# A stream kept in one SBUF array from the first block's end to the last stage, and one reordered stage behind the attention

### What is the reference?

```python
# B, C, L = 4 images, 64 channels, 56*56 = 3136 tokens; T = B*L = 12544; CH = 448 tokens; layernorm has no gain or bias
h = tokens(x)
h = layernorm(h + mamba_block(h))        # its residuals and its MLP end in close_block
h = layernorm(h + experts_ref(h))        # experts; the norm is the front of norm_qkv
h = layernorm(h + attention_ref(h))      # norm_qkv, attention, and the stages behind it
h = layernorm(h + router_ffn(h))         # finish; router_ffn adds h once more
...
def experts_ref(xf):                     # 8 experts, the most probable one is taken
    H = gelu(xf @ W1 + b1)
    probs = softmax(H @ Wg + bg)
    ...
    out = out + where(assign == e, probs[:, e:e + 1] * (H @ Wd[e] + bd[e]), 0.0)

def attention_ref(x):                    # 8 heads of 8 channels
    q, k, v = (qkv[0] * SCALE, qkv[1], qkv[2])
    attn = softmax(einsum('bhqd,bhkd->bhqk', q, k) + block_mask(N))
    return einsum('bhqk,bhkd->bhqd', attn, v)

def router_ffn(x):
    weights = x @ wr + br                # one number per token
    ...                                  # the upper half of the tokens goes through an MLP
    return processed + x
```

### What does the change do?

One array keep, 128 partitions by 6272 float32, is allocated ahead of close_block and lives to the end. close_block, experts, norm_qkv, the stage behind the attention and finish read and update it in place, unit by unit; a1, t2, a2, t3 and a3 are no longer stored or loaded. In the attention POOL adds the four strips in four steps (two of them move the upper partitions down) and stores one sum per block. add_attention and the norm behind it become one stage, after_attention, in which the units of both run staggered. The diff, cut to its core:

```diff
-        m2, t1 = m.sb("m2", [128, NU, CH]), m.sb("t1", [128, NU, CH])
-        hid, a1 = m.sb("hid", [128, 2, 2, 2, CH]), m.sb("a1", [128, 4, CH])
+        m2, keep = m.sb("m2", [128, NU, CH]), A["keep"]
+        hid = m.sb("hid", [128, 2, 2, 2, CH])
...
-                dve.wait_ge(out[u % 4], 32 * (u // 4))
-                dve.tensor_tensor(a1[:, u % 4, :], ps[:, CEN[u % 3], 0:CH], rstd[:, u % RW, :],
+                dve.tensor_tensor(keep[:, unit_of(u)], ps[:, CEN[u % 3], 0:CH], rstd[:, u % RW, :],
                                   ALU.mult).then_inc(a1_done.sem, 1)
...
-            for u in range(NU):
-                a1_done.wait(pool, u)
-                for s in range(2):
-                    pool.dma_start(A["a1"][:, s * HALF_T + u * CH:s * HALF_T + u * CH + CH],
-                                   a1[C * s:C * s + C, u % 4, :]).then_inc(out[u % 4], 16)
-            for i in range(4):
-                pool.wait_ge(out[i], 32 * len(range(i, NU, 4)))
+            hs_done.wait(pool, NU - 1)
...
-                    pe.wait_ge(x_in[g % 3], 32 * (g // 3 + 1))
...
-                        mm = pe.matmul(ps_h[:, s, 0:CH], w1[half, 128 * i:128 * i + 128], x[half, g % 3, p, :],
+                        mm = pe.matmul(ps_h[:, s, 0:CH], w1[half, 128 * i:128 * i + 128], keep[half, unit_of(2 * g + p)],
...
-                    dve.wait_ge(out[g % 2], 32 * (g // 2))
-                    cols = slice(TT * blocks[n][0], TT * blocks[n][-1] + TT)
-                    dve.tensor_tensor(t2[:, g % 2, cols], ps_t[:, 0:TT * len(blocks[n])],
-                                      x[:, g % 3, :, :].rearrange("c p t -> c (p t)")[:, cols], ALU.add).then_inc(added.sem, 1)
...
+                    at = g * HALF_G + TT * blocks[n][0]
+                    cols = slice(at, at + TT * len(blocks[n]))
+                    dve.tensor_tensor(keep[:, cols], ps_t[:, 0:TT * len(blocks[n])], keep[:, cols],
+                                      ALU.add).then_inc(added.sem, 1)
...
-                    pe.wait_ge(x_in[n % RX], 32 * (n // RX + 1))
                     a2_done.wait_free(pe, n, 2)
-                    pe.matmul(ps_cen[n % 2][:, 0:CH], center[:], x[:, n % RX, :], start=True, stop=True).then_inc(cen_mm.sem, 1)
+                    pe.matmul(ps_cen[n % 2][:, 0:CH], center[:], keep[:, unit_of(n)], start=True, stop=True).then_inc(cen_mm.sem, 1)
...
-                    a2_done.wait(pool, n)
-                    for s in range(2):
-                        pool.dma_start(A["a2"][:, columns(n, s)], a2[C * s:C * s + C, i, j * CH:j * CH + CH]).then_inc(a2_out, 16)
-                if n >= 4:
-                    store(pool, n - 4, 1, k_out)
-            pool.wait_ge(a2_out, 16 * 2 * N)
+            for n in range(N):
+                store(pool, n, 1, k_out)
...
-                        act.wait_ge(out[bank], (it + (p + dh) // 2) * (64 * NJ) + 64 * ((h * NJ + c) // 2))
+                        halved.wait_free(act, n * NJ + (dh * NJ + c))
...
-                    for k in range(4):
-                        pool.dma_start(A["att"][bass.ds(n * 4 + k, 1), :, c * CH:c * CH + CH].rearrange("g r t -> (g r) t"),
-                                       o4[32 * k:32 * k + HD + 1, bank, :]).then_inc(out[bank], 16)
+                    summed.wait_free(pool, n * NJ + c)
+                    pool.tensor_tensor(low[:, bank, :], o4[64:128, bank, :], one[64:128, :].broadcast_to([64, CH]), ALU.mult).then_inc(lowered.sem, 1)
+                    lowered.wait(pool, 2 * (n * NJ + c))
+                    pool.tensor_tensor(o2[:, bank, :], o4[0:64, bank, :], low[:, bank, :], ALU.add).then_inc(halved.sem, 1)
+                    halved.wait(pool, n * NJ + c)
+                    pool.tensor_tensor(low[0:32, bank, :], o2[32:64, bank, :], one[32:64, :].broadcast_to([32, CH]), ALU.mult).then_inc(lowered.sem, 1)
+                    lowered.wait(pool, 2 * (n * NJ + c) + 1)
+                    pool.wait_ge(out[bank], it * (16 * NJ) + 16 * ((p * NJ + c) // 2))
+                    pool.tensor_tensor(o1[:, bank, :], o2[0:32, bank, :], low[0:32, bank, :], ALU.add).then_inc(summed.sem, 1)
+                    summed.wait(pool, n * NJ + c)
+                    pool.dma_start(A["att"][bass.ds(n, 1), :, c * CH:c * CH + CH].rearrange("g r t -> (g r) t"),
+                                   o1[0:HD + 1, bank, :]).then_inc(out[bank], 16)
...
+def after_attention(nc, sems, A):
+    R, N, RO, RW = HEADS * (HD + 1), 2 * NJ, 3, 3
+    with ExitStack() as ctx:
+        m = Place(nc, "rest", ctx, sems)
+        pick = m.sb("pick", [R, 2, C])
...
+        o, keep = m.sb("o", [R, RO, 2, CH]), A["keep"]
+        ld, rec, y, t3 = (m.sb(n, [128, RW, CH]) for n in ("ld", "rec", "y", "t3"))
...
+        block = ctx.enter_context(nc.Block())
+        weights = [(pick, "c_pick"), (center, "c_center"), (mean, "c_mean"), (eps, "c_eps"), (wr, "wr"), (br, "br"), (bv, "b_v")]
...
+        @block.sync
+        def _(sp):
+            for t, a in weights:
+                sp.dma_start(t[:], A[a]).then_inc(w_in, 16)
+            for n in range(N):
+                i, j = divmod(n, NJ)
+                num_mm.wait_free(sp, n, RO)
+                den_mm.wait_free(sp, n, RO)
+                for s in range(2):
+                    rows = A["att"][(i + 2 * s) * HEADS:(i + 2 * s) * HEADS + HEADS].rearrange("n r t -> (n r) t")
+                    sp.dma_start(o[:, n % RO, s, :], rows[:, j * CH:j * CH + CH]).then_inc(o_in[n % RO], 16)
+        @block.tensor
+        def _(pe):
...
+            pe.wait_ge(w_in, NW)
+            for n in range(N + 5):
+                if 3 <= n < N + 3:
+                    u = n - 3
+                    squares.wait(pe, u)
+                    lns.wait_free(pe, u, 1)
+                    pe.matmul(ps_var[:, 0:CH], mean[:], sq[:, u % RW, :], start=True, stop=True).then_inc(var_mm.sem, 1)
+                if n < N:
+                    pe.wait_ge(o_in[n % RO], 32 * (n // RO + 1))
+                    for kind, ps, used, mm in ((1, ps_den, lds, den_mm), (0, ps_num, quots, num_mm)):
+                        used.wait_free(pe, n, 2)
+                        for s in range(2):
+                            mult = pe.matmul(ps[n % 2][C * s:C * s + C, 0:CH], pick[:, kind, :], o[:, n % RO, s, :],
+                                             start=True, stop=True, tile_position=(0, C * s))
+                        mult.then_inc(mm.sem, 1)
+                if 2 <= n < N + 2:
+                    u = n - 2
+                    added.wait(pe, u)
+                    a3_done.wait_free(pe, u, 2)
+                    pe.matmul(ps_cen[u % 2][:, 0:CH], center[:], t3[:, u % RW, :], start=True, stop=True).then_inc(cen_mm.sem, 1)
+                if n >= 5:
+                    u = n - 5
+                    a3_done.wait(pe, u)
+                    w_read.wait_free(pe, u, 1)
+                    pe.matmul(ps_w[:, 0:CH], wr[:], keep[:, unit_of(u)], start=True, stop=True).then_inc(w_mm.sem, 1)
+        @block.scalar
+        def _(act):
...
+            act.preload_act_table_set("natural_log_exp_and_others")
+            act.wait_ge(w_in, NW)
+            for n in range(N + 3):
+                if n >= 3:
+                    u = n - 3
+                    var_mm.wait(act, u)
+                    rstds.wait_free(act, u, RW)
+                    act.activation(ln[:, u % RW, :], ps_var[:, 0:CH], ACT.Ln, bias=eps[:]).then_inc(lns.sem, 1)
+                if n < N:
+                    den_mm.wait(act, n)
+                    recs.wait_free(act, n, RW)
+                    act.activation(ld[:, n % RW, :], ps_den[n % 2][:, 0:CH], ACT.Ln).then_inc(lds.sem, 1)
+                if n >= 3:
+                    u = n - 3
+                    lns.wait(act, u)
+                    a3_done.wait_free(act, u, RW)
+                    act.activation(rstd[:, u % RW, :], ln[:, u % RW, :], ACT.Exp, scale=-0.5).then_inc(rstds.sem, 1)
+                if n < N:
+                    lds.wait(act, n)
+                    quots.wait_free(act, n, RW)
+                    act.activation(rec[:, n % RW, :], ld[:, n % RW, :], ACT.Exp, scale=-1.0).then_inc(recs.sem, 1)
+                if 2 <= n < N + 2:
+                    u = n - 2
+                    cen_mm.wait(act, u)
+                    var_mm.wait_free(act, u, RW)
+                    act.activation(sq[:, u % RW, :], ps_cen[u % 2][:, 0:CH], ACT.Square).then_inc(squares.sem, 1)
+        @block.vector
+        def _(dve):
...
+            dve.wait_ge(w_in, NW)
+            for n in range(N + 6):
+                if n >= 6:
+                    u = n - 6
+                    w_mm.wait(dve, u)
+                    dve.wait_ge(w_out[u % 2], 16 * (u // 2))
+                    dve.tensor_scalar(w_row[:, u % 2, :], ps_w[0:2, 0:CH], br[:], None, ALU.add).then_inc(w_read.sem, 1)
+                if 3 <= n < N + 3:
+                    u = n - 3
+                    rstds.wait(dve, u)
+                    squares.wait(dve, u)
+                    added.wait(dve, u)
```

(150 more changed lines are left out.)

77 lines of the change are left out of this document (20 added, 57 removed).

### What does the profiler show before the change?

How to read it: one execution, slowest core, us unless ns; L and a number is a source line. 1 busy time by engine, 2 the same in 40 slices (tenths; PEclk the granted TensorE clock), 3 DMA queues, 4 the chain that set the end, 5 groups by cost and what they waited for, 6 DMA issues and landing times. The chain is left out here.

```text
span 5251.4 us, 87349 instructions
## 1 busy us (share of the span) xinstructions
PE 4126.8 (79%) x24000; PEld 1258.1 (24%) x24000; DVE 3885.0 (74%) x4475; ACT 3108.8 (59%) x6262; POOL 1939.9 (37%) x1916
## 2 busy tenths in 40 slices
PE   4957577777777765986399999999999999999657
PEld 1223111111111122442022222222222222222222
DVE  2458799999999941663688888888888888887124
ACT  2457455555555546214077777777777777787434
POOL 0022699999999931002011111111111111111131
PEclk9978666676666677996599999999999999999888
DMA  5247211111111031004411111111111111110342
GB/s 115 86 151 237 77 43 37 34 43 43 42 43 40 31 80 45 21 19 113 100 46 47 46 40 38 44 47 47 47 42 37 42 47 47 45 45 21 93 121 55
DMA packets 205338, 315.08 MB, mean 60 GB/s; under 512 B 77760, under 2 KB 168746, under 8 KB 204394
## 3 DMA queue, kind: packets, MB, share of 16 engines
q1 hardware_dynamic: 149254, 215.90, 14.6%
q0 software_dynamic: 53280, 93.29, 6.4%
q10 hardware_dynamic: 2372, 0.60, 0.1%
HBM read 200.38 MB, written 108.34 MB: 59 GB/s over the span
## 5 line engine op out<-in xcount | busy, mean ns | idle before, releaser
L1912 DVE TENSOR_REDUCE sb_att_pm<-att_ps_m 128x2 f32<-128x784 f32 (+10 forms) x1920 | 1873.9, 1027 | 388.0 <-PE att_ps_m L1871 330.5
L1894 ACT ACTIVATE sb_att_prob<-att_ps_s 128x448 f32<-128x448 f32 (+5 forms) x3744 | 1701.1, 535 | 595.0 <-PE att_ps_s L1842 515.2
L1937 POOL DMA_DIRECT2D mid_att<-sb_att_o x896 | 448.2, 501 | 1959.2 <-ACT sb_att_o L1901 1830.8
L1842 PE MATMUL att_ps_s<-sb_att_qb,sb_att_kb 64*128 64x448 bf16 (+5 forms) x3744 | 926.5, 355 | 135.6 <-ACT sb_att_prob L1894 55.5
L1857 PE MATMUL att_ps_o<-sb_att_prob,sb_att_vh 128*32 128x448 f32 (+5 forms) x7488 | 1002.8, 541 | 0.0
L914 DVE TENSOR_TENSOR_SCAN sb_scan_h<-scan_ps_dt,sb_scan_last,sb_scan_drive 128x448 f32<-128x448 f32 x896 | 963.8, 1131 | 0.6 <-ACT scan_ps_dt L878 0.6
L946 POOL TENSOR_TENSOR sb_scan_ch<-sb_scan_h,sb_scan_mid 128x896 f32<-128x896 f32 x448 | 920.0, 2074 | 0.4
L878 ACT ACTIVATE scan_ps_dt<-scan_ps_dt,sb_scan_a_neg 128x448 f32<-128x448 f32 x896 | 506.8, 604 | 568.0 <-PE scan_ps_dt L852 567.7
L1871 PE MATMUL att_ps_m<-sb_att_kb,sb_att_qb 64*128 64x392 bf16 (+10 forms) x3840 | 618.9, 353 | 151.3 <-DVE sb_att_pm L1912 84.8
L852 PE MATMUL scan_ps_dt<-sb_scan_dtq,sb_scan_sel 96*128 96x448 bf16 x896 | 349.9, 486 | 231.2 <-DVE sb_scan_h L914 230.4
L1842 PEld LDWEIGHTS att_ps_s<-sb_att_qb,sb_att_kb 64*128 64x128 bf16 x3744 | 275.9, 93 | 981.8 <-ACT sb_att_prob L1894 869.1
(11 more groups left out here) (270 smaller groups left out, 3639.8 us busy)
## 6 DMA issues: line engine op xcount, KB each, us to landing
sb_att_qb<-mid_q_rows SPq DMA_DIRECT2D x768, 49.0 KB
sb_scan_mid<-mid_mamba SPq DMA_DIRECT2D x28, 896.0 KB
mid_mamba<-sb_inp_res POOLq DMA_DIRECT2D x28, 672.0 KB, 6.1
mid_dt_parts<-sb_inp_parts POOLq DMA_DIRECT2D x28, 672.0 KB, 6.4
sb_att_kb<-mid_k_rows SPq DMA_DIRECT2D x128, 147.0 KB
mid_att<-sb_att_o POOLq DMA_DIRECT2D x896, 15.8 KB, 2.1
sb_norm_o<-mid_att SPq DMA_DIRECT2D x84, 168.0 KB
sb_att_kb<-mid_k_rows SPq DMA_DIRECT2D x128, 98.0 KB
```

Source lines behind the costliest of these rows:

```text
L1842: mult = pe.matmul(ps_s[s][:, live:CH], kb2[rows, p, k0:k0 + KT], qb2[rows, p, q0 + live:q0 + CH], start=True, stop=lo >= hi)
L1894: act.activation(prob[:, s, kt % 4, live:CH], ps_s[slot(p, tile, NT, NS)[0]][:, live:CH], ACT.Exp).then_inc(exps.sem, 1)
L1912: dve.tensor_reduce(pm[:, h, t, 2 * k:2 * k + 2], ps_m[s][:, :, 0:w], AX_X, ALU.max).then_inc(max_read.sem, 1)
L1937: pool.dma_start(A["att"][bass.ds(n * 4 + k, 1), :, c * CH:c * CH + CH].rearrange("g r t -> (g r) t"), o4[32 * k:32 * k + HD + 1, bank, :] ...
```

### How long did it take before?

| what | before |
|---|---|
| time, median of three runs | 5259.49 us |
| time of the profiled execution | 5253.04 us |
| span of the profile | 5251.4 us |
| TensorE (PE) busy | 4126.8 us, 79% |
| VectorE (DVE) busy | 3885.0 us, 74% |
| ScalarE (ACT) busy | 3108.8 us, 59% |
| GpSimd (POOL) busy | 1939.9 us, 37% |
| DMA | 315.08 MB, mean 60 GB/s |
| granted TensorE clock, mean | 0.851 |

### What happened to the run time?

Change in run time: -2.4%.

The kernel takes 5131.67 us (median of four runs, 5124.75 to 5141.01) against 5260.77 us before: a ratio of 0.9758, 95% interval 0.9744 to 0.9772, or 129 us less. It lies in the predicted range, 21 us under the predicted 5153 us. The profiled execution took 5124.75 us, with a span of 5123.0 us and a mean granted clock of 0.852.

The account below looks back on a forecast made before the run. The prediction took waiting on DMA to bound the part behind the attention. It summed 5259 us less 97 (behind the attention) and 12 (three boundaries up front), plus 3 (POOL's tail), to 5153 us, range 5115 to 5195.

Parts of the forecast that it names:

- POOL's tail: Behind the attention's last block: POOL's longer tail, with its added operations, costs 3 us.
- the length of the new stage: Stage behind the attention: units 60 us, filling and emptying 15, clock 8; 83 us in place of 180.
- The 4.3 us per unit: New stage, TensorE: three full matmuls and two column-split pairs take 3.9 us, with hand-overs 4.3 us per unit.
- the 8 us for a clock below full: New stage: a clock below full adds some 8 us.
- Filling (at half clock as well) and emptying: New stage: filling and emptying it take 15 us.
- The fourteen units, put at 60 us: New stage: fourteen units on all 128 partitions, at 4.3 us each, take 60 us.
- waiting on DMA: Behind the attention: the time goes to waiting on DMA; add_attention's matmuls wait 48.3 us for loads.
- The gap of almost 9 us per round: Old add_attention: each of the seven rounds opens with almost 9 us in which nothing arrives.
- 97 us saved behind the attention: Behind the attention: the new stage takes 83 us in place of 180, saving 97.
- the two stages last about 180 us after the first logarithm: Old add_attention and norm: from the first logarithm at 4932.29 us, with the norm still running at 5110.97, about 180 us.
- 12 us at three boundaries up front: Ahead of the attention: loads of x and waits for stored a1, t2 and a2 fall away, saving 12 us together.
- the stretch of 187 us: Attention, as a risk: POOL's traffic stretches the 1873.9 us of reductions by a tenth, adding 187 us, to about 5340 us.

Follow-up runs that it names:

- the run cut in two: The kernel after, with after_attention cut into an add stage and a norm stage behind each other, both on keep: 5145.98 us, ratio 0.9783.
- both edits: The kernel before, with POOL's sum of the four strips and two buffers for each of add_attention's loads: 5191.8 us, ratio 0.9862.

### Why was the prediction right, and where its terms were off?

**The main cause.** The kernel won because add_attention had loaded and worked in turns, and because it summed four partial sums per block with matmuls. A load could only start when its single buffer came free, which the kernel before shows once per round:

```profile
4927.33 12.33 PE L2041 MATMUL norm_ps<-sb_norm_o,sb_norm_pick 96*128 96x448 f32 x24 [15.58 <-DMA sb_norm_x<-mid_a]
4939.19 0.67 DVE L2075 SCALAR_TENSOR_TENSOR sb_norm_t<-sb_norm_y,sb_norm_bv,sb_norm_x 64x448 f32<-64x448 f32 x1
4940.02 1.32 SPq L2029 DMA_DIRECT2D sb_norm_o<-mid_att  x3
4945.18 11.94 PE L2041 MATMUL norm_ps<-sb_norm_o,sb_norm_pick 96*128 96x448 f32 x24 [5.52 <-DMA sb_norm_x<-mid_a]
```

TensorE ends a round's 24 matmul records, VectorE's addition frees the buffer at 4939.86, the next load is issued at 4940.02, and TensorE has waited 5.52 us when it starts again. The six waits between the seven rounds are 32.7 us. In the kernel before, a second buffer for each load alone made the kernel 5216.57 us and cut this stage from 132.2 to 94.0 us; POOL's sum of the four strips alone gave 5231.59 us and 91.2 us; both together gave 5191.8 us and 57.2 us. That is 75 of the 117.5 us won behind the attention, and 75 of the 128.4 us between the two spans. By the traces these 75 us are nearly all in two places: the waits between the rounds (32.7 us to none) and the matmuls, a third as many (82.7 us to 42.2). The rest of the 117.5 us is read from the lengths of stages, and of its parts the fusing alone was tried by itself: wide units on the kept array with a ring of three loads bring 9 more in this part (57.2 to 48.4), the norm without loads and stores of the stream 22 (76.6 to 54.6), fusing the two 12 (103.0 to 91.2). The forecast of 5153 us was 21 us too high mainly because it counted 20.5 us too little as saved behind the attention and 12 too little ahead of it; POOL's tail, 4.8 us longer than forecast, took a part of that back.

**Right, in part by luck: the length of the new stage, put at 83 us from its first logarithm.** It was 83.5 us (4919.68 to 5003.13). The 4.3 us per unit forecast at full clock were 4.25 us, and the 8 us for a clock below full were 8.3: three gaps between units of 7.48, 7.47 and 6.15 us in place of 4.25. Two other terms missed by 8 us each and cancelled. Filling (at half clock as well) and emptying, put at 15 us, took 23.4 (14.4 to the first unit's result at 4934.12, 9.0 behind the start of the last at 4994.16). The fourteen units, put at 60 us, took 51.7 without the clock's part: thirteen gaps lie between fourteen results, and the last three were 2.8 to 3.6 us. The 4.3 us rested on one matmul of 448 columns taking 0.75 us and on a pair of column halves costing little more. With the clock at 2.4 GHz the pair's four records span 0.92 to 0.97 us, the two records of one full matmul 0.92 to 1.02 us. The Trainium skill, "TensorEngine Tiling (Array Packing)", section Overview, gives up to twofold speed for a dimension of at most 64; this trace agrees.

**Half right: "waiting on DMA" as what bounds the old stage.** The wait was there, but it was one of turns and not of bandwidth. The gap of almost 9 us per round that the prediction took for loads was ScalarE's; TensorE waited 5.2 to 5.6 us of each round for loads, and the rest of the gap was the round's first matmuls. With the fourfold read put back into the new kernel, DMA moved 209 GB/s and TensorE had no wait in the steady part; the kernel took 5137.28 us, 6 us more, which is within the noise, and the stage 7.3 us more. The Trainium skill, "Trainium Kernel Development and Optimization", section Best Practices, says to double-buffer so that DMA overlaps compute; the 132.2 to 94.0 us of the second buffer agree.

**Wrong in size: 97 us saved behind the attention; it was 117.5.** The step that failed is "the two stages last about 180 us after the first logarithm". The prediction ended them at ScalarE's last operation, 5110.97 us. VectorE worked to 5114.50, the last store was issued and landed after that, and finish started only at 5129.72: 197 us. The new stage ends 4.1 us after VectorE's last operation (4999.06 to 5003.13), the old one 15.2: its store issues went on for another 7.7 us, to 5122.21. The wait ahead of the first logarithm fell as well, from 11.2 to 7.7 us.

**Wrong in size: 12 us at three boundaries up front; they were 24.0.** The prediction priced the loads at a stage's start, whose waits are mostly for weights, and too little the stores at its end. With the stores of a1 and t2 put back alone, VectorE stood 7.50 us between close_block and experts in place of 1.49, and 6.8 in place of 0.8 behind experts: the two waits for stores alone are 12.0 us. The other 12.0 us lie inside the stages (2.4 in close_block, 3.1 in experts, 6.5 from norm_qkv's first issue to the attention's); no run took them apart.

**Too small: 3 us for POOL's tail; it was 7.8.** The term's mechanism was right, but another wait came with it. From the end of ScalarE's last copy to the end of the last store's issue it took 2.5 us before and 5.2 after, where POOL's four operations stand in a row: 2.8 us more, close to the 3. The other 5.0 us come behind the store's issue, when no engine works. The trace's records of POOL's sequencer, which the views leave out, show an instruction DRAIN ahead of the barrier of 2.35 us (from 4917.92) before and of 7.99 us (from 4903.16) after, and the other engines go on only behind it. It took 7.98 to 7.99 us in every run with POOL's sum and 2.35 in the run with two buffers alone, which has no sum. At the end of the norm, where the new stage has its router's numbers alone to store, it took 5.29 us before and 1.20 after. What sets its length is open.

**Right: POOL does not slow the attention.** Its operations took 0.92 to 1.13 us for the forecast 1 us, and the reductions 1874.7 us against 1873.9, so the stretch of 187 us that the prediction named as its risk did not come. (The blocks that it put 11.3 us apart are 11.2 in its rows and 10.7 on average.) The attention was 3.1 us longer, 0.13%; a run without POOL's sum, the one with two buffers alone, shows the same 3.1 us (2524.96 to 4918.10), so POOL's sum need not be what made it longer.

### What carries over to other kernels?

A stage whose loads wait for the buffer that the same round is still using pays load and work one after the other: look in the timeline for a wait that comes back once per round while DMA and TensorE are busy in turns, and try a second buffer before cutting bytes. Here it took 38 us from the stage; the quartered read took 41, mostly by its fewer matmuls, and cost 8 at POOL's tail. Count a stage to the first issue of the next one, not to its last arithmetic operation: here each of two boundaries with a store cost 6 us on top, and the norm's took 15 us against 4. A long chain on one engine behind the last block of a pipelined stage is paid in full once, even where it is hidden in all the others; look also at what that engine does between its last operation and the barrier.

### What did the runs show of the hardware that I had not expected?

TensorE can work with almost no pause at half clock. In the first 32 us of after_attention it was busy 17.90 of 20 and 12.37 of 13 us at a granted 0.50, and in the add stage of the run cut in two, which has only pairs of 72 by 64 matmuls, 20.00 of 20 and 21.18 of 22 us, at 0.50 throughout. The old add_attention with both edits, on matmuls of 72 by 128, was busy 20.00 of 20 and 21.52 of 22 us at 0.50; with two buffers alone, on matmuls of 96 by 128, it was granted 0.89 to 1.00. The clock rose in after_attention during the first matmul of the router, at 4951.06 us: it took 1.42 us, the full matmul ahead of it 1.86, the one behind it 0.92. Until then TensorE had paused 0.63 us once per unit, ahead of the variance matmul; a unit went from 7.48 to 4.25 us. What raised the clock was not tried.

POOL's DRAIN ahead of a barrier can take longer than the store in front of it: 7.99 us behind the attention with POOL's sum, where the store landed 2.4 us after its issue; 2.35 us without the sum.
